# An edge pass with all lags one step longer and a softmax chain spread over three steps

## The diff under test

The three lags grow by one step. In the group chain `turn_carry` moves from the first to the second half of the group's step 1 and `shift_rows` to the end of that step on VectorE; the exponential and `turn_weights` move to the start of step 2; ScalarE's part is split in two, the exponential before the first resumption of the mixer and the copy into the ring after it. In the mixer TensorE's second turn (bank `m2T`), W1 and the first half of W2 come half a step later, and so do ScalarE's reads of them; a `yield` less at the end keeps 18 halves.

```diff
--- before.py
+++ after.py
@@ -34,7 +34,7 @@
 PG = GC // 2
 ROWS = GC * HALF
 SLOTS = ROWS + 2
-WEIGH_LAG, SUM_LAG, ADD_LAG = 5, 6, 7
+WEIGH_LAG, SUM_LAG, ADD_LAG = 6, 7, 8
 CG = -(-NCH // P)
 NCP = CG * P
 EP, EF = 125, 800
@@ -824,8 +824,8 @@
                         ins = TE.matmul(bank[b][:, i * C:(i + 1) * C], lhsT=hT[:, c, i * P:(i + 1) * P], rhs=WM[:, c, :],
                                         start=c == 0, stop=c == CC - 1)
                 ins.then_inc(full[b], 1)
-                yield
-                yield
+                for _ in range(3):
+                    yield
                 bw, kw = psum.at("wm", g)
                 TE.wait_ge(empty[bw], kw)
                 b, k = psum.take(BG, "m2T", g)
@@ -926,15 +925,15 @@
                 expand(p)
             if at_ == 0 and 1 <= g <= SG:
                 turn_scores(g - 1)
-            if at_ == 1 and 1 <= g <= SG:
-                turn_carry(g - 1)
+            if at_ == 2 and 1 <= g <= SG:
+                turn_weights(g - 1)
             next(work, None)
             if p >= SUM_LAG:
                 scatter(p - SUM_LAG)
             if at_ == 0 and 1 <= g <= SG:
                 turn_ends(g - 1)
             if at_ == 1 and 1 <= g <= SG:
-                turn_weights(g - 1)
+                turn_carry(g - 1)
             next(work, None)
         for _ in work:
             pass
@@ -1223,12 +1223,13 @@
                     yield
                     yield
                 yield
-                yield
 
 
         def group_weights(g):
             A.wait_ge(shifted, g + 1)
             A.activation(ex_row[g % 2], ex_row[g % 2], ACT.Exp).then_inc(ex_rows, 1)
+
+        def put_weights(g):
             A.wait_ge(ex_turned, g + 1)
             A.wait_ge(scored, last_of(g) + 1)
             for part in range(2):
@@ -1261,9 +1262,11 @@
 
         for p in range(NPAIR + SUM_LAG):
             g, at_ = divmod(p, PG)
+            if at_ == 2 and 1 <= g <= SG:
+                group_weights(g - 1)
             next(work, None)
-            if at_ == 1 and 1 <= g <= SG:
-                group_weights(g - 1)
+            if at_ == 2 and 1 <= g <= SG:
+                put_weights(g - 1)
             if WEIGH_LAG <= p < NPAIR + WEIGH_LAG:
                 weigh(2 * (p - WEIGH_LAG))
             next(work, None)
@@ -1958,8 +1961,6 @@
                     product(p, i)
             if at_ == 0 and 1 <= g <= SG:
                 row_tops(g - 1)
-            if at_ == 1 and 1 <= g <= SG:
-                shift_rows(g - 1)
             if p < NPAIR:
                 score(p)
             if (a + 1) % PG == 0 and 0 <= a + 1 < NPAIR:
@@ -1972,6 +1973,8 @@
             if at_ == 0 and 1 <= g <= SG:
                 chain_rows(g - 1)
             next(work, None)
+            if at_ == 1 and 1 <= g <= SG:
+                shift_rows(g - 1)
         for _ in work:
             pass
```

## What the kernel has to compute

```python
xn = layernorm(x)
# typed graph attention: per edge and head a score, a softmax over the edges of one target, a weighted sum
aw = q_att[etype, col_idx]; msg = v_msg[etype, row_idx]
score = sum(aw * k[row_idx]) * pri[etype] / 8
ex = exp(score - segment_max(score, col_idx))
agg = segment_sum(ex / segment_sum(ex)[col_idx] * msg, col_idx)
gnn = sigmoid(skip) * typed_matmul(agg, a_linears)
# mixer: linear attention with elu+1 over all nodes, then Wm, layernorm, W1, relu, W2, layernorm
m = layernorm(attend(xn) @ Wm, g1, b1)
mix = xn + layernorm(relu(concat(xn, m) @ W1) @ W2, g2, b2)
x = x + gnn + mix
# feed-forward on the half of the nodes with the largest router weight
x = x + ffn(layernorm(x))
```

## Where the time went without the edit

| quantity | value |
|---|---|
| median of 3 runs | 2439.8 us |
| profiled execution | 2434.01 us |
| its span in the profile | 2432.8 us |
| TensorE matmul busy | 2009.4 us, 83% |
| VectorE busy | 1795.9 us, 74% |
| ScalarE busy | 1482.9 us, 61% |
| GpSimd busy | 1227.6 us, 50% |
| mean granted TensorE clock | 0.936 |
| bytes moved | 587.07 MB, mean 241 GB/s |

### Profiler output for the unedited kernel

How to read it: one execution, slowest core, us unless ns; L and a number is a source line. 1 busy time by engine, 2 the same in 40 slices (tenths; PEclk the granted TensorE clock), 3 DMA queues, 4 the chain that set the end, 5 groups by cost and what they waited for, 6 DMA issues and landing times.

```text
span 2432.8 us, 38642 instructions
## 1 busy us (share of the span) xinstructions
PE 2009.4 (83%) x10608; PEld 1494.8 (61%) x10608; DVE 1795.9 (74%) x4736; ACT 1482.9 (61%) x4969; POOL 1227.6 (50%) x1220
## 2 busy tenths in 40 slices
PE   5899998996888888888888888888888873852999
PEld 4765555554666666666666676766666651742666
DVE  8957766644888888888888888888888874676111
ACT  5745555553767767777777777777767655540222
POOL 2233334336656665665556665666655531566221
PEclk9999999998999999999999999999999986985999
DMA  6748889998878887887877888888777875762110
GB/s 216 272 167 327 324 324 295 344 382 293 273 254 257 259 262 251 272 260 253 252 248 253 262 268 252 262 259 262 258 257 257 228 167 183 244 243 86 37 63 27
DMA packets 272209, 587.07 MB, mean 241 GB/s; under 512 B 45659, under 2 KB 186209, under 8 KB 265339
## 3 DMA queue, kind: packets, MB, share of 16 engines
q0 software_dynamic: 93936, 387.70, 47.7%
q1 hardware_dynamic: 178059, 196.89, 24.9%
HBM read 407.88 MB, written 176.99 MB: 240 GB/s over the span
## 4 chain that ended last, share of the span: by engine, by line
PE 47%; DVE 30%; issue 8%; ACT 7%; DMA 5%; DVEq 2%; SPq 1%; POOL 0%; POOLq 0%; ACTq 0%
PE bank L882 8%; PE bank L847 7%; PE bank L712 7%; PE bank L871 5%; ACT arena L1249 4%; PE bank L1035 4%; PE bank L1046 4%; DVE arena L1865 4%; DMA arena<-chunk_rel 4%; PE bank L691 3%; DVE arena L1855 3%; PE bank L773 2%; DVE arena L1941 2%; PE bank L562 2%; DVE arena L1912 2%
## 5 line engine op out<-in xcount | busy, mean ns | idle before, releaser
L2225 POOL DMA_INDIRECT arena<-table,arena x880 | 867.7, 986 | 568.4 <-PE bank L882 344.6
L1249 ACT ACTIVATE arena<-arena 128x64 f32<-128x64 f32 x3520 | 858.4, 339 | 0.0
L882 PE MATMUL bank<-arena 128*128 128x260 f32 x1760 | 487.2, 418 | 54.4 <-ACT arena L1249 35.1
L882 PEld LDWEIGHTS bank<-arena 128*128 128x128 f32 x1760 | 337.4, 204 | 151.7 <-ACT arena L1249 65.0
L1855 DVE TENSOR_TENSOR arena<-bank,arena 128x512 f32<-128x512 f32 x440 | 300.4, 684 | 115.0 <-PE bank L871 109.4
L871 PE MATMUL bank<-arena 128*128 128x256 bf16 x2640 | 336.2, 279 | 1.3 <-DVE arena L1855 1.3
L871 PEld LDWEIGHTS bank<-arena 128*128 128x128 bf16 x2640 | 258.8, 100 | 62.1 <-issue 2.3
L1865 DVE TENSOR_REDUCE arena<-arena 128x16 f32<-128x1024 f32 x220 | 265.8, 1208 | 11.9 <-DVE arena L1855 0.5
L562 PE MATMUL bank<-arena 128*128 128x128 f32 (+1 forms) x643 | 127.0, 306 | 157.9 <-ACT arena L1196 63.3
L712 PE MATMUL bank<-arena 64*128 64x512 f32 x832 | 208.5, 617 | 16.9 <-DVE arena L1594 11.7
L562 PEld LDWEIGHTS bank<-arena 128*128 128x128 f32 (+1 forms) x643 | 84.0, 152 | 198.5 <-ACT arena L1196 68.5
(11 more groups left out here) (306 smaller groups left out, 3075.6 us busy)
## 6 DMA issues: line engine op xcount, KB each, us to landing
arena<-q_parts SPq DMA_DIRECT2D x440, 192.0 KB
arena<-chunk_rel SPq DMA_DIRECT2D x220, 128.0 KB
arena<-table,arena POOLq DMA_INDIRECT x880, 4.9
xl_and_sum<-arena SPq DMA_DIRECT2D x13, 1024.0 KB, 5.2
node_rows<-arena SPq DMA_DIRECT2D x24, 512.0 KB, 6.6
arena<-in_x SPq DMA_DIRECT2D x12, 512.0 KB, 7.0
xn<-arena SPq DMA_DIRECT2D x12, 512.0 KB, 6.7
xT<-arena SPq DMA_DIRECT2D x12, 512.0 KB, 6.4
```

The costliest lines, as they stand in the source:

```text
L882: ins = TE.matmul(bank[b][:, 0:AW], lhsT=so[p % 2][:, c % 2, j, :], rhs=ring[:, c % NR, j, EX0:EX0 + AW], start=j == 0, stop=j == HALF - 1)
L1249: ins = A.activation(seg, seg, ACT.Copy, scale=rows[:, EX0 + h:EX0 + h + 1])
L2225: G.indirect_dma_start(ring[:, i % NR, j, :], None, d_tab_rows[0:N * R, :], bass.IndirectOffsetOnAxis(ap=idxE[:, g, j, c:c + 1], axis=0)). ...
```

## On the chip

Change in run time: +1.3%.

The kernel after takes 2477.1 us (median of 10 runs, 2464.5 to 2478.9) against 2439.4 us before (10 runs): a ratio of 1.0132, 95% interval 1.0104 to 1.0161. It is slower by 1.3%, where 2405 us was forecast. The ratio and its interval are estimated from all runs together; they are not the quotient of the two medians, which is 1.0155.

A forecast was written before the change was run, and what follows sets the result against it. No engine was full in the edge pass: TensorE and VectorE, each 86% busy, wait for each other in turn. 2439.8 - 42 (shorter waits) + 4 (drain) = 2402, rounded up to 2405 us for the ring; range 2370 to 2441 us.

The forecast's parts named there:

- two waits of TensorE: Edge pass, per 1000 us: 41.1 us for VectorE's scan chain, 43.9 us for the mixer's norm; two thirds, 57 us, would go.
- The term of 42 us: Edge pass of about 1420 us: shorter steps gain 28 to 30 us per 1000, so 42 us over the pass.
- the 57 us per 1000: Edge pass: the two thirds of TensorE's scan-chain and norm waits expected to go; half taken as shortening the step.
- the exponential and its transpose get half a step each too: Edge pass, group chain: both were said to get half a step more; no size in us of their own.
- The drain: After the last product: one more pair to weight, 16 scalings costing 3.8 us, entered as 4 us.
- The ring: Ten pairs of gathered rows, released a step later: 12.6 us left for landing, not always enough; forecast rounded up to 2405 us.
- The strongest way to slower: Edge pass: gathers land late, VectorE waits 0.3 us more per step, 66 us over 220 steps; slower in all 0.12.
- the 2468 us: Whole kernel's time if gathers land late: 66 us of row waits, the drain's 4 us, the 42 us gained.

## Review

### Why the prediction was wrong

**The main cause.** The change made TensorE wait for ScalarE's queue. The turn of the weights (a transpose on TensorE) now stands at the head of TensorE's step 2, ahead of the scatter and the mixer, and needs an exponential that stands at the head of ScalarE's step 2, behind the mixer's norm and the weighting of step 1. TensorE waited 85.2 us there over the pass, 6.9 us before the change. With TensorE's dependence on that exponential taken away (it turned the shifted rows, and a second exponential was taken with the copy into the ring) and ScalarE's number of instructions and its waits for the norm and the shift left as they were, the kernel took 2447.2 us, a ratio of 1.0006 (0.9979 to 1.0032) to the kernel before, against 1.0132 with it. Putting the exponential behind the turn in the kernel before, where this wait was 6.9 us, gave 0.9995 (0.9964 to 1.0027), so the edit has no gain of its own. Not all of the 85.2 us was ScalarE's: with the dependence gone the turn still waited 44.2 us for VectorE's shift. The 41 us that went fit the 38 us by which TensorE's idle time in the pass fell. Moving only the turn behind the scatter gave back about a third of the loss by the middle of the estimates (1.0091, 1.0060 to 1.0123), and ScalarE then waited 104.2 us for the turned weights, against 12.5 us.

**The step that failed.** The prediction summed two waits of TensorE, for the scan chain and for the mixer's norm, and expected two thirds of them to go and half of that to shorten the step, a gain of 42 us that VectorE was to make by waiting less for TensorE's expansion. The waits went, and all of them: 73.0 and 60.0 us over the pass became none. But TensorE's idle time rose from 214 to 246 us, and VectorE's wait for the expansion grew from 109.4 to 115.8 us. The term of 42 us was a loss of 35.6 us between the first and the last score reduction. (Half of the 57 us per 1000 that were to go is 40 us over the pass and not 42, which changes nothing.) The sentence that "the exponential and its transpose get half a step each too" counted as slack what was the new wait: shift, exponential and turn all move half a step, so the exponential and its transpose gain nothing on the instruction that each waits for. The prediction asked how much later the consumer stands, and not how much later its producer comes and what ScalarE has in its queue ahead of it. With the carry turn and the shift put back where they were, and the exponential and its turn left, the kernel was as slow (1.0143) and the wait 70.1 us, though the shift stood half a step earlier in VectorE's order and the exponential waited for it once (14.2 us), not in 21 groups (53.0 us). In the longest of the waits in the kernel after, an exponential of 0.30 us could have started at 1167.23 us and stood in line until 1169.51.

The Trainium skill's page "PSUM — Partial Sum Buffer", section "Engine vs sequencer instructions", states that the queues of ScalarE, VectorE and GpSimdE are strict FIFO and that TensorE's matmuls start in program order. By this rule a late predecessor delays every successor on both engines. The trace agrees: rows shifted at 1167.23, exponential at 1169.51 behind twelve other instructions of ScalarE since 1165.71, and TensorE idle for 6.8 us. For the last 2.3 us of them the scatter behind the turn had its bank free and was held by the turn alone.

**The mixer's half step.** The mixer's second turn half a step later removed a 60 us wait of TensorE and moved it to the next thing that TensorE needs of a busy VectorE: the sums' banks, of which there are two. With the mixer's move alone the wait at the scatter for a sum's bank rose from 15.7 to 76.9 us and the kernel was slower by 0.45% (0.21 to 0.69%). In the longest of these waits (4.1 us) VectorE came to its add only after the norm's chain, on which it had worked from 1037.6 to 1041.2 us. On top of the rest it cost nothing that can be told: the change without it measured 1.0145, with it 1.0132.

**The drain.** 3.8 us were forecast for one more pair to weight behind the last product; the stretch behind the last score reduction grew by 3.7 us. In six other kernels with the longer lags it grew by 1.2 to 8.1 us, so that the agreement is this close is partly luck; the two with the lags as before have 0.2 and 0.3 us. With the lags alone the kernel measured 1.0025 (0.9998 to 1.0052).

**The ring.** The strongest way to slower was named as late gathers. The trace after has no wait for gathered rows among VectorE's, and the lags alone did not make the loss. The direction was named and its mechanism was another; that the 2468 us put to it lie near the measured 2477.1 is luck.

**What stays open.** With TensorE's wait for ScalarE's exponential out of the way the kernel is level with the kernel before, not faster, though the 73 us for the scan chain and the 60 us for the norm are gone. TensorE's idle time in the pass is 208 us against 214, but its matmul busy time for the same instructions is 1226.9 us against 1210.9, which is more than the idle time gave. In that kernel TensorE waits 108 us at the scatter and 44 us at the turn, both for VectorE, and its granted clock in the pass is 0.92 against 0.95. That VectorE sets the pace there, and that the lower clock makes the longer busy time, is what these rows suggest; no run took work from VectorE or held the clock, so neither is shown. The 4.2 us ahead of the first score reduction stay open too: it starts at 570.2 us before, 574.4 after, and at 570.7 to 574.6 in the other kernels, one profiled execution each.

### What to carry to other kernels

A wait that a schedule change removes is a gain only if the engine then finds nothing else to wait for. Before moving an instruction with a semaphore to the head of a step, list what its producer's engine has in line ahead of it, in the worst alignment of the loops that share it. Where a cheap operation on a third engine sits between two others, try to move it behind the hand-over: an exponential of each element is the same on either side of a transpose, and moving it took ScalarE out of the way from VectorE's shift to TensorE's turn. It gained 1.2% where the turn waited for ScalarE, and nothing where it did not (0.9995).

### What the runs showed of the hardware

TensorE's granted clock fell during the longest wait and stayed low behind it. In the kernel after, the 7 us up to 1163 us have a clock of 1.00 (2.4 GHz), with TensorE busy for 6.73 us. The 7 us from 1163 to 1170 us, in which it was busy for 0.17 us, have a mean of 0.65. From 1171 to 1175 us it is 0.50 (1.2 GHz), though TensorE was busy all the time:

```profile
1156.00:1163.00 7.00, 6.73 (x43) 5.07 (x41) 6.76 (x20) 2.75 (x12) 5.02 (x6) 1.00 1.01 347
1163.00:1170.00 7.00, 0.17 (x2) 0.14 (x1) 6.41 (x23) 4.10 (x13) 2.61 (x3) 0.65 0.73 243
1171.00:1175.00 4.00, 4.00 (x13) 3.09 (x13) 1.91 (x4) 1.71 (x8) 0.73 (x1) 0.50 0.02 7
```

So this wait cost more than its own length. Eight scatter matmuls took 2.05 us ahead of it; at 1170.16, behind the wait, four took 2.10 us:

```profile
1159.19 2.05 PE L881 MATMUL bank<-arena 128*128 128x260 f32 x8 [0.27 <-DVE arena L1944]
...
1170.16 2.10 PE L881 MATMUL bank<-arena 128*128 128x260 f32 x4
```

The clock did not decide between the kernel after and the one in which TensorE no longer waits for ScalarE's exponential. That kernel had the same 0.92 in the pass and even 8 us more of matmul busy time, and it was 30 us faster.
